# Probabilities turned by 32x32 blocks on VectorE and moved through HBM, with the product with V four heads behind the scores

## What was changed

The sixteen identity products of a head and their PSUM tile go. VectorE now turns each normalised 128x512 probability tile in 32x32 blocks into a buffer X. Four DMAs store X to HBM in pieces of 512 B, and four bring it back with tokens along the partitions; ScalarE cuts off the high part and GpSimd makes the low part, both from SBUF. The product with V now runs four heads behind the scores (LAG), V and the output product stand at the end of a sequence's last step, the scores have four PSUM banks in place of two, and the probabilities three slots in place of four. The query order on the partitions is permuted by this, so the rows of x and of the output are moved by DMAs with another pattern. The loop over the two middle groups is unrolled, and x comes in quarters. The diff is cut to its core:

```diff
...
-                    elif kind == "C":
-                        j = s[2]
-                        if j == 0:
...
-                            pe.wait_ge(norm_done, NS * g + TT * n + TT)
-                        if TT * n + j >= 2:
-                            pe.wait_ge(c_lo, NS * g + TT * n + j - 1)
-                        for t in range(TT):
-                            last = tr(ps_c[:, (TT * n + j) % 2, P * t:P * t + P], prob[:, t, P * j:P * j + P],
-                                      ident[:, :])
-                        last.then_inc(c_done, 1)
+LAG = 4
+SLOTS_P = 3
+SLOTS_D = 3
...
+    for n in range(HG, NH):
+        g, b, h = head(n)
+        steps += [("K", n), ("Q", n)]
+        if n in (NH - 4, NH - 3):
+            steps += x(1, 0, 2 * (n - NH + 4), 2 * (n - NH + 4) + 2)
+        steps += d(n - LAG) + s(n)
+        if clump(n):
+            y, vv = clump_tiles(n)
+            steps += vv + y
+            if g == 0 and b < B - 1:
+                steps += x(0, b + 1)
...
+    put(DVE_EXTRA, ("S", _n, 1), ("inv", _n, 0))
+    put(DVE_EXTRA, ("S", _n, 2), ("inv", _n, 1), ("turn", _n, 0))
+    put(DVE_EXTRA, ("S", _n, 3), ("inv", _n, 2), ("turn", _n, 1))
+    put(DVE_EXTRA, _next[0], ("inv", _n, 3), ("turn", _n, 2))
+    put(DVE_EXTRA, _next[1], ("turn", _n, 3))
...
+        p_mid = nc.dram_tensor("p_mid", (SLOTS_D, S // SQ, SQ, TT, P), F32, kind="Internal").ap()
...
+        x_turned = X[:, :].rearrange("p (s i c) -> p s i c", s=S // SQ, i=TT)
+        x_out = X[:, :].rearrange("p (s e) -> p s e", s=S // SQ)
...
+            def send_out(n):
+                sp.wait_ge(turned, TT * n + TT)
+                for q in range(TT):
+                    sp.dma_start(p_mid[n % SLOTS_D, :, :, q, :].rearrange("s k e -> k s e"),
+                                 x_out[SQ * q:SQ * q + SQ]).then_inc(p_stored, 16)
+            def bring_back(n):
+                sp.wait_ge(p_stored, 16 * TT * (n + 1))
+                for j in range(TT):
+                    if n:
+                        sp.wait_ge(c_lo, TT * (n - 1) + j + 1)
+                    sp.dma_start(rawT[:, j, :], p_mid[n % SLOTS_D, TT * j:TT * j + TT].rearrange("s k q e -> (s k) (q e)")) \
+                        .then_inc(p_loaded[j], 16)
...
+            for n in range(1, NH):
+                send_out(n - 1)
+                others(n)
+                if n > 1:
+                    bring_back(n - 2)
...
+            def normalise(n, t):
+                at = TT * n + t
+                pool.wait_ge(inv_done, at + 1)
+                nc.gpsimd.tensor_scalar(prob[:, at % SLOTS_P, :], prob[:, at % SLOTS_P, :], row_inv[:, t:t + 1], 1.0,
+                                        ALU.mult, ALU.mult).then_inc(norm_done, 1)
+            def low_part(n, j):
+                pool.wait_ge(c_hi, TT * n + j + 1)
+                nc.gpsimd.tensor_tensor(probT[:, LO, j, :], rawT[:, j, :], f(probT[:, HI, j, :]),
+                                        ALU.subtract).then_inc(c_lo, 1)
...
+                elif kind == "cut":
+                    j = tile[2]
+                    act.wait_ge(p_loaded[j], 16 * (n + 1))
+                    if n and j == 0:
+                        act.wait_ge(m_done, AT[("O", n - 1)] + 1)
+                    nc.scalar.copy(probT[:, HI, j, :], rawT[:, j, :]).then_inc(c_hi, 1)
...
+                elif kind == "turn":
+                    t = tile[2]
+                    at = TT * n + t
+                    dve.wait_ge(norm_done, at + 1)
+                    if t == 0 and n:
+                        dve.wait_ge(p_stored, 16 * TT * n)
+                    v.transpose(x_turned[:, :, t, :], prob[:, at % SLOTS_P, :].rearrange("p (s c) -> p s c", c=SQ)) \
+                        .then_inc(turned, 1)
```

More of the change, by code:

```diff
@@ L31 @@
 SLOTS = B * HG
[L34 to L62, removed]
@@ L65, in mlp_order, with head, clump, clump_tiles @@
[L65 to L72, removed]
+NH = G * SLOTS
+LAG = 4
+SLOTS_P = 3
+SLOTS_D = 3
+def head(n):
+    return n // SLOTS, n % SLOTS // HG, n % HG
+def clump(n):
+    return n % HG == HG - 1 and n > HG
+def clump_tiles(n):
+    g, b, _ = head(n)
+    og, ob = (g, b - 1) if b else (g - 1, B - 1)
+    return [("Y", og, ob, i) for i in range(TT)], [("V", g, b, j) for j in range(TT)]
+def pe_order():
+    def x(stage, b, k0=0, k1=KT):
+        return [("X", stage, b, k) for k in range(k0, k1)]
+    def s(n):
+        return [("S", n, t) for t in range(TT)]
+    def d(n):
+        return [("D", n, j) for j in range(TT)]
+    def v(j):
+        return [("V", 0, 0, j)]
+    steps = x(0, 0)
+    steps += [("K", 0)] + v(0) + v(1) + [("Q", 0)] + v(2) + s(0)
+    steps += [("K", 1), ("Q", 1)] + v(3) + s(1)
+    steps += [("K", 2), ("Q", 2)] + s(2)
+    steps += [("K", 3), ("Q", 3)] + x(0, 1) + s(3)
+    for n in range(HG, NH):
[9 more added lines that the diff above has]
+                steps += x(0, b + 1)
+    def hh(u, j0=0, j1=4):
+        return [("H", u, j) for j in range(j0, j1)]
@@ L79, in mlp_order @@
     for u in range(3, B * JG):
-        steps += (h(u + 1) if u + 1 < B * JG else []) + z(u)
+        steps += (hh(u + 1) if u + 1 < B * JG else []) + z(u)
     return steps
@@ L92, in after @@
     return out
[L95 to L126, removed]
@@ L129 @@
[L129 to L143, removed]
@@ L174 @@
-LAST_EXTRA = {}
-for _b in range(2):
-    _n = HG * (_b + 1)
+ORDER = pe_order()
+DONE, STARTED = [], []
+for _s in ORDER:
+    _tile = ("O", _s[1]) if _s[0] == "D" else _s
+    if _tile not in STARTED:
+        STARTED.append(_tile)
+    if _s[0] != "D" or _s[2] == TT - 1:
+        DONE.append(_tile)
+M_KINDS = "XKQVOYZ"
+M_STARTED = [t for t in STARTED if t[0] in M_KINDS]
+AT = {t: n for n, t in enumerate(t for t in DONE if t[0] in M_KINDS)}
+HI_AT = {t: n for n, t in enumerate(t for t in DONE if t[0] in "XKQVO")}
@@ new lines, with put @@
+BANK = {t: n % 4 for n, t in enumerate(M_STARTED)}
+NEED = {t: AT[M_STARTED[n - 4]] + 1 for n, t in enumerate(M_STARTED) if n >= 4}
+def put(extra, tile, *items):
+    extra.setdefault(tile, []).extend(items)
+ACT_EXTRA, DVE_EXTRA = {}, {}
+for _n in range(NH):
+    _d = ("O", _n - 1)
+    if _n == 0:
+        put(ACT_EXTRA, ("S", LAG - 1, 3), *[("cut", 0, j) for j in range(TT)])
+    elif _n + LAG - 1 < NH:
+        put(ACT_EXTRA, _d, ("cut", _n, 0), ("cut", _n, 1))
+        put(ACT_EXTRA, ("S", _n + LAG - 1, 0), ("cut", _n, 2))
+        put(ACT_EXTRA, ("S", _n + LAG - 1, 1), ("cut", _n, 3))
+    else:
+        put(ACT_EXTRA, _d, *[("cut", _n, j) for j in range(TT)])
+    _next = clump_tiles(_n)[1][:2] if clump(_n) else (("K", _n + 1), ("Q", _n + 1))
+    put(DVE_EXTRA, ("S", _n, 1), ("inv", _n, 0))
[3 more added lines that the diff above has]
+    put(DVE_EXTRA, _next[1], ("turn", _n, 3))
@@ new lines, in put_stage0 @@
+def put_stage0(b, sums, affs, hats):
+    for _i in range(TT):
+        put(DVE_EXTRA, sums[_i], ("sum", b, _i))
+        put(DVE_EXTRA, affs[_i], ("aff", b, _i), ("mom", b, _i))
+        put(DVE_EXTRA, hats[_i], ("hat0", b, _i))
+put_stage0(1, [("V", 0, 0, 0), ("V", 0, 0, 1), ("Q", 0), ("V", 0, 0, 2)],
+           [("K", 1), ("Q", 1), ("V", 0, 0, 3), ("K", 2)], [("Q", 2)] * 4)
+for _b in (2, 3):
+    _n = HG * _b
+    _y, _v = clump_tiles(_n - 1)
+    put_stage0(_b, [("K", _n - 4), ("Q", _n - 4), ("K", _n - 3), ("Q", _n - 3)],
+               _v[1:] + _y[:1], [_y[1], _y[1], _y[2], _y[2]])
@@ L324, in build @@
         xT_loaded = [sem(f"xT_loaded{n}") for n in range(2)]
+        p_stored = sem("p_stored")
+        p_loaded = [sem(f"p_loaded{j}") for j in range(TT)]
+        turned = sem("turned")
         acc_init = [sem(f"acc_init{b}") for b in range(B)]
@@ L329, in build @@
         w_hi = sem("w_hi")
-        w_split = sem("w_split")
+        w_ready = [sem(f"w_ready{m}") for m in range(4)]
         m_done = sem("m_done")
@@ new lines, in _, with others @@
+            first_use(0)
+            sp.wait_ge(ada_sb, 6)
+            sp.dma_start(ada_mid, ada[:, :]).then_inc(ada_stored, 16)
+            def others(n):
+                g, b, h = head(n)
+                if n in (3, 8, 12):
+                    keep_x(n // HG + (n < HG))
+                if n in (4, 8, 12):
+                    first_use(n // HG)
+                nxt = n + HG
+                if SLOTS <= nxt < NH:
+                    ng, nb, quarter = head(nxt)
+                    if quarter == 0:
+                        if nxt == SLOTS:
+                            sp.wait_ge(xT_stored[0], 32)
+                        if nxt == SLOTS + HG:
+                            sp.wait_ge(xT_stored[1], 32)
+                        sp.wait_ge(m_done, AT[("V", *((ng, nb - 2) if nb >= 2 else (ng - 1, nb + 2)), TT - 1)] + 1)
+                    load_xT(xT_mid[0], nb, quarter)
+                if n % SLOTS == 12 and g < G - 1:
+                    load_raw(qkv_v[MK][g + 1], 4 * (g + 1))
+                if n % SLOTS == 15 and g < G - 1:
+                    load_raw(qkv_v[MQ][g + 1], 4 * (g + 1) + 1)
```

(238 more changed lines are left out.)

599 lines of the change are left out of this document (186 added, 413 removed).

## The computation

```python
x1 = _ln(x) * (1.0 + scale1) + shift1
qkv = (x1 @ qkv_w + qkv_b).reshape(Bc, Tc, 3, H, DH)
q, k, v = (qkv[:, :, 0], qkv[:, :, 1], qkv[:, :, 2])
attn = jnp.einsum('bthd,bshd->bhts', q, k) * scale
attn = jax.nn.softmax(attn, axis=-1)
attn_out = jnp.einsum('bhts,bshd->bthd', attn, v).reshape(Bc, Tc, INNER)
attn_out = attn_out @ out_w + out_b
x = x + gate1 * attn_out
```

## The kernel as it stood

| | |
|---|---|
| median of 3 runs | 1646.25 us (1646.15 to 1646.53) |
| the profiled execution | 1645.32 us, span 1643.6 us |
| TensorE busy | 1592.6 us (97%) |
| VectorE, ScalarE, GpSimd busy | 902.0, 573.8, 433.8 us |
| DMA | 139.27 MB, mean 85 GB/s |
| granted TensorE clock | 0.995 of full speed |
| chain that ended last | PE 84%, of it the identity products 6% (L1238); DVE 7%, ACT 4% |

### Profiler output for the unedited kernel

How to read it: one execution, slowest core, us unless ns; L and a number is a source line. 1 busy time by engine, 2 the same in 40 slices (tenths; PEclk the granted TensorE clock), 3 DMA queues, 4 the chain that set the end, 5 groups by cost and what they waited for, 6 DMA issues and landing times.

```text
span 1643.6 us, 20359 instructions
## 1 busy us (share of the span) xinstructions
PE 1592.6 (97%) x7438; PEld 1279.1 (78%) x7438; DVE 902.0 (55%) x1589; ACT 573.8 (35%) x1166; POOL 433.8 (26%) x535
## 2 busy tenths in 40 slices
PE   5889999999999999999999999999999999999998
PEld 2277878788788888888888888887877888888887
DVE  5677767644545454455546455556656673434356
ACT  1136353533535353344435334433426231111110
POOL 3732222243412123422102342312223232303000
PEclk9899999999999999999999999999999999999999
DMA  9323030402111010202101020202013367333232
GB/s 336 123 79 109 1 109 27 154 26 103 43 36 52 1 52 26 100 6 78 51 1 52 27 78 26 90 9 101 1 58 103 103 249 276 128 128 128 103 115 102
DMA packets 33497, 139.27 MB, mean 85 GB/s; under 512 B 2400, under 2 KB 2464, under 8 KB 26728
## 3 DMA queue, kind: packets, MB, share of 16 engines
q1 hardware_dynamic: 33392, 137.91, 23.5%
HBM read 108.49 MB, written 29.42 MB: 84 GB/s over the span
## 4 chain that ended last, share of the span: by engine, by line
PE 84%; DVE 7%; ACT 4%; POOL 2%; issue 2%; DMA 1%; SPq 0%; POOLq 0%; DVEq 0%
PE ps_m L1149 57%; PE ps_s L1149 15%; PE ps_c L1238 6%; PE ps_c L1149 5%; ACT prob L798 1%; ACT ps_m L764 1%; DVE raw L841 1%; DVE neg_max L1014 1%; ACT xT L753 1%; POOL prob L674 1%; DVE stats L893 1%; DVE acc L927 1%; DVE xT L965 0%; ACT probT L804 0%; DVE raw L924 0%
## 5 line engine op out<-in xcount | busy, mean ns | idle before, releaser
L1149 PE MATMUL ps_m<-xT,W 128*128 128x512 f32 x1536 | 394.2, 399 | 2.4 <-DVE xT L965 1.8
L674 POOL TENSOR_SCALAR prob<-prob,row_inv 128x512 f32<-128x512 f32 x256 | 177.3, 697 | 704.0 <-DVE row_inv L961 704.0
L1149 PEld LDWEIGHTS ps_m<-xT,W 128*128 128x128 f32 x1536 | 278.8, 188 | 57.8 <-DVE xT L965 4.6
L798 ACT ACTIVATE prob<-ps_s,neg_max 128x512 f32<-128x512 f32 x256 | 174.7, 686 | 314.0 <-DVE neg_max L1014 314.0
L1149 PE MATMUL ps_m<-probT,V 128*128 128x512 f32 x768 | 210.7, 397 | 0.0
L1149 PE MATMUL ps_s<-QK 128*128 128x512 f32 x768 | 203.5, 399 | 7.1 <-ACT prob L798 5.5
L1014 DVE TENSOR_REDUCE neg_max<-ps_s 128x1 f32<-128x512 f32 x256 | 170.8, 686 | 53.6 <-PE ps_s L1149 53.3
L1023 DVE TENSOR_TENSOR probT<-ps_c,probT 128x512 fp32r<-128x512 f32 x256 | 169.4, 684 | 51.3 <-ACT probT L804 51.2
L1149 PEld LDWEIGHTS ps_s<-QK 128*128 128x128 f32 x768 | 137.9, 188 | 54.2 <-ACT prob L798 20.3
L1149 PE MATMUL ps_m<-W,xT 128*128 128x512 f32 x768 | 179.5, 391 | 0.0
L1149 PE MATMUL ps_m<-W,O 128*128 128x512 f32 x768 | 178.4, 390 | 0.0
(11 more groups left out here) (143 smaller groups left out, 1497.8 us busy)
## 6 DMA issues: line engine op xcount, KB each, us to landing
xT<-xT_mid SPq DMA_DIRECT2D x24, 2048.0 KB, 7.9
xT_mid<-xT SPq DMA_DIRECT2D x8, 2048.0 KB, 7.3
raw<-in_L_cond_qkv_w SPq DMA_DIRECT2D x12, 1024.0 KB, 6.1
raw<-in_L_cond_ffn_w SPq DMA_DIRECT2D x8, 1024.0 KB, 6.1
acc<-in_x SPq DMA_DIRECT2D x4, 1024.0 KB, 8.1
ada_raw<-in_L_cond_ada_w SPq DMA_DIRECT2D x4, 1024.0 KB, 11.4
raw<-in_L_cond_out_w SPq DMA_DIRECT2D x4, 1024.0 KB, 5.0
x_mid<-acc SPq DMA_DIRECT2D x4, 1024.0 KB, 5.3
```

The lines of the kernel that those rows point to most:

```text
L674: nc.gpsimd.tensor_scalar(prob[:, t, :], prob[:, t, :], row_inv[:, t:t + 1], 1.0, ALU.mult, ALU.mult).then_inc(norm_done, 1)
L798: nc.scalar.activation(prob[:, t, :], ps_s[:, (TT * n + t) % 2, :], ACT.Exp, bias=neg_max[:, t:t + 1], accum_out=row_sum[:, t:t + 1]).then ...
L1149: last = mm(out_ap, stationary(a, k), moving(c, k), start=(k == 0 and n == 0), stop=(k == last_k - 1 and n == len(PAIRS) - 1))
```

## On the chip

Run time went up by 1.8%.

The changed kernel took 1676.74 us (median of 4 runs, 1673.39 to 1678.58) against 1646.39 us: ratio 1.0181, 95% interval 1.0164 to 1.0199. It is 1.8% slower, and the interval is clear of 1. The prediction was faster, 1585 us.

What follows compares the result with a forecast made beforehand. The prediction took TensorE to bound the kernel in the attention steps. From 1646 us it took 101 for the identity products and added 40 for store-loop stalls, giving 1585 us, with 1554 to 1648 for eight in ten.

Steps and rivals of the forecast that it cites:

- The identity products cost 1.6 us a head, 101 us: TensorE, attention steps: sixteen identity products hold up the work behind by 1.6 us; dropping them for 64 heads saves 101 us.
- A block turn costs what the subtraction did: VectorE, each head: four block turns replace four 0.68 us subtractions, estimated at the same time.
- in busy time VectorE and GpSimd fit: Attention steps: added work, including 8 us a head on GpSimd, fits beside a TensorE step of 11.2 us.
- The store loop: One buffer X: store near 7 us plus 5.7 us of work, 12.7 against 11.2; 40 us lost in all.
- 2.5 us of every four heads: TensorE stall left by the store loop, V and output products absorbing the rest; 16 x 2.5 = 40 us.
- The 40 ns a packet: Store of X in 2048 packets of 512 B: 128 on each engine take 5.1 us, the store near 7.
- 3 us of slack: Store loop: the next turn is wanted 3.5 us after a head's last turn; some 3 us more are slack.
- The other matmuls stay: TensorE: only the identity products go; a step without V and output product keeps 48 matmuls, 11.2 us.
- the sum 1646 - 101 + 40: Whole kernel: time before, less the identity products' 101 us, plus 40 us of store-loop stalls, gives 1585 us.
- The strongest other side: Store of X at 65 ns a packet takes about 10 us, loop 15.7, 112 us lost, 1657; slower had chance 0.15.

## Review

### Why the prediction was wrong

Main cause of the measured outcome: the change frees TensorE of 2.0 us a head, 128 us in all, and new waits between in-order engines, with slower matmuls around them, take 156 us back (both are estimates from timelines). The prediction priced one of these waits, at 40 us, and left about 115 us out. The one it priced is the largest tested one, VectorE's wait for the one buffer X. The turns stood in front of the last row maximum and of the next head's K and Q, and each head's first turn waited until the megabyte of the head before was stored (7.4 us). With the four turns moved behind Q, and one more probability slot, the kernel took 1632.8 us in place of 1676.7, faster than the 1645.4 of the kernel before: taking this one wait away is enough to turn slower into faster. (That kernel makes room for the slot by adding the first half of a projection twice, so it shows a time and not a correct layer; the move and the slot were not timed apart.) Storing the same bytes in 8 KB pieces, with VectorE's order and three slots as they were, took 1639.1 us, though the probabilities then come back in another order.

The steps of the prediction, one by one:

- *The identity products cost 1.6 us a head, 101 us.* Too small: a short step of 48 matmuls fell from 12.9 to 10.88 us, 2.0 a head and 128 us. The distance between starts of one block misses what the products around it lose: six matmuls behind identity products took 1.64 us, others 1.52.
- *A block turn costs what the subtraction did, and in busy time VectorE and GpSimd fit.* Right: 701 ns against 684, and in the middle groups with late turns every short step is 10.9 us while GpSimd makes its low parts beside it (1301 ns each). That fit holds for the plain steps only.
- *The store loop: store near 7 us, loop 12.7 us, 2.5 us of every four heads, 40 us.* Right in mechanism and size: store 7.4, loop 12.8, and moving the turns gained 42 us. In the two middle groups it was 22 us over 32 heads, 2.7 for every four. Storing the same bytes in 8 KB pieces cut the store to 6.2 us and gained 37 us. Some luck is in it. The 40 ns a packet were a guess that no row priced; the trace shows 42. And 2.5 us does not follow from the terms given: three short steps, each 1.5 us over, less 3 us of slack make 1.5.
- *"The other matmuls stay", and "what is added fits beside it in busy time": all but those two terms stands at nothing in the sum 1646 - 101 + 40.* This is the step that failed, by about 115 us. With 128 in place of 101 and 42 in place of 40 the sum would have been 1560, or 1558 for the span; the span was 1671.7. The sum was taken from one plain step and multiplied by 64; the stretches that are not plain, which the change also reordered, were never laid out. Of these 115 us two parts were tested. The first load of w2, the MLP's second weight, was issued behind the last heads' transfers on SyncE: earlier, it gained 14 us. The second normalisation waited on VectorE for GpSimd's residual additions, which stand behind the new low parts: one head later, it gained 16 us. With these two and the later turns together the kernel took 1602.0 us.
- *The strongest other side: 65 ns a packet, loop 15.7 us, 1657 us.* The direction came true, but not by this way: a packet took 42 ns and the store 7.4 us, not 10; the time came from the stretches around.

About 84 us stay lost against the 1515.6 us that the span would be with 2.0 us a head off and nothing lost, and their causes are read from traces, not shown. Half of them, 42 us, lie before the scores of head 16. There VectorE's chain for the next sequence (affine, moments, normalise), then sixteen x transposes, their modulation and K stand one after the other at the end of a sequence's last step, where the kernel before had spread the transposes over an earlier one. With the later turns and the earlier load that step took 44.9 us in place of the 32.6 of other groups: 3.3 waiting for the normalised x, 3.6 transposes, 3.6 waiting for their parts, 1.6 from slower K and Q. (The kernel before paid for this work too: two short steps of 15.5 and 15.2 us a sequence in place of 12.9.) Putting a product with V before the transposes gained 1.6 us only, so a cure must shorten or spread the chain; that wasn't tried. About 12 us lie at the group changes, where TensorE waits 4 to 5 us for GpSimd's split of a weight, and about 27 behind the scores of the last head.

A part of the loss is not waiting but slower work. The windows of the changed kernel:

```profile
60.00:402.70 342.70, 289.97 (x1183) 225.08 (x1182) 214.54 (x401) 131.40 (x274) 164.87 (x175) 0.92 0.62 160
1280.00:1320.00 40.00, 27.76 (x116) 22.91 (x117) 11.68 (x19) 3.45 (x6) 15.01 (x14) 0.81 0.45 132
```

The columns are the stretch, its length, busy us (count) of PE, PEld, DVE, ACT and POOL, then the granted clock, the DMA share and GB/s. The granted clock is 0.92 of 2.4 GHz in the first stretch, where the kernel before had 0.99, and 0.81 around the wait of 20.4 us before the first second-layer product; means like these mix the two levels of 2.4 and 1.2 GHz. Behind that wait 24 matmuls took 7.1 us in place of 5.6. The Trainium skill ("TensorE: Matmul & The Clock Gate", Part 1: The HAM clock gate) says that the array runs at 1.2 GHz after idle time and at 2.4 when kept busy; the trace agrees (0.81 and 7.1 us behind the idle 20.4). Over the run the granted clock was 0.964 in place of 0.995, which is about 120 us of the span at the lower level (2 x 0.036 x 1671.7) in place of 16. By its records TensorE was busy in 77 us of them, in 11 before, and the starts of 128x512 matmuls lie 0.427 us apart there, 0.227 elsewhere. So some 30 us, an estimate, are the same matmuls at a lower clock. With all three edits the clock was still 0.968, so most of these 30 us are among the 84 that stay.

Over the run DMA throughput was not the limit: the 16 engines were busy for 59.4% of the span, and with the later turns nearly the same traffic left every plain step at 10.9 us. Within one store it was: from 639 to 644 us the engines were 99% busy, and the 7.4 us of the store are mostly their 128 packets each.

### What to carry to other kernels

When work is taken off the bounding engine, write down for each in-order queue what stands behind every new wait; a wait in front of a row maximum or of the next operand costs the bounding engine directly, and the same wait moved behind them, with one more slot, cost nothing in the plain steps here (42 us gained over the kernel). Price a reordering stretch by stretch: first group, plain step, last group and entry of the next stage. A sum that multiplies one plain step by the number of heads came within 2 us for its own mechanism, in part by luck, and was blind to three quarters of the loss.

### What the runs showed of the hardware that was not expected

- SyncE needs time for its own issues: the four issues of a store of 1 MB in 512 B pieces took 3.4 to 3.8 us, and 2.7 us in 8 KB pieces. The packets run beside them: the first started 0.8 us after the first issue.
- A store of the 1 MB of X to HBM kept the 16 DMA engines 99% busy for 5 of its 7.4 us. A packet of 512 B took 42 ns there, one of 8 KB took 559 ns in the kernel that stored such pieces, so pieces 16 times as large shortened the whole store only to 6.2 us.
- A block turn of 128x512 f32 in 32x32 blocks takes 0.70 us on VectorE, the same as a subtraction of that size. The Trainium skill ("VectorE: DVE Perf Modes", The three transpose paths) says that VectorE turns within 32x32 blocks only. The trace has one such turn for each tile (256 of them), and here the blocks are put in their places by the store to HBM and the load back.
- Sixteen 128x128 identity products, whose starts lie 1.5 to 1.6 us apart in all, cost the stream of matmuls 2.0 us: short steps of 48 other matmuls took 12.9 us with them and 10.88 without.
- At the lower granted clock the starts of 128x512 matmuls lay 427 ns apart, at the higher 227 ns.
